# A vision tower on one core: first loads in pieces and reordered, last balancing on 128 partitions

## What was changed

Token weights and images of group 0 are loaded in three pieces, group 1's images in two, all ahead of or behind `data` and `tables` as the diff shows; the first waits of TensorE are moved to the products that use the data; VectorE's averaging kernel moves from the front into the pipeline's second step. The last balancing works on a tile of 128 partitions by 33 rows by 8 experts: 64 tokens of the first 32 images in the lower half, of the last 32 in the upper half, and the 65th token of all 64 images as a 33rd row of the lower half (ones in the upper half). TensorE spreads the gates into it by products with the identity and turns it back by others.

```diff
-              ("mean", P), ("iota_p", 1), ("iota", P), ("block_base", 1), ("ones", P),
+              ("mean", P), ("iota_p", 1), ("iota", P), ("block_base", 1), ("list_of_image", P // EXPERTS1), ("image_in_list", GI),
+              ("ones", P),
...
+        FIRST = ((0, 5, S.first0, S.first0), (5, 11, S.first1, S.first1), (11, KT, S.first2, S.x0))
+        SECOND = ((0, 9, S.second0), (9, KT, S.x1))
+        first_waits = {0: ((S.first0, 32),), 5: ((S.first1, 32),), 11: ((S.first2, 32), (S.x0, 32))}
+        second_waits = {0: ((S.second0, 16),), 9: ((S.x1, 32),)}
+
         block = ctx.enter_context(nc.Block())
 
         @block.sync
         def _(sp):
+            for k0, k1, w_done, done in FIRST:
+                sp.dma_start(w[:, k0 * DIM:k1 * DIM], A["tok_w"][:, k0 * DIM:k1 * DIM]).then_inc(w_done, 16)
+                sp.dma_start(x[0][:, k0 * GP:k1 * GP], A["x"][0][:, k0 * GP:k1 * GP]).then_inc(done, 16)
+            sp.dma_start(w[0:KREST, KT * DIM:], A["tok_w_rest"]).then_inc(S.first2, 16)
+            sp.dma_start(x[0][0:KREST, KT * GP:], A["x_rest"][0]).then_inc(S.x0, 16)
             sp.dma_start(R.data[:, :], A["data"]).then_inc(S.data_in, 16)
-            sp.dma_start(w[:, 0:KT * DIM], A["tok_w"]).then_inc(S.wmade, 16)
-            sp.dma_start(w[0:KREST, KT * DIM:], A["tok_w_rest"]).then_inc(S.wmade, 16)
+            sp.dma_start(R.tables[:, :], A["tables"]).then_inc(S.setup, 16)
+            for k0, k1, done in SECOND:
+                sp.dma_start(x[1][:, k0 * GP:k1 * GP], A["x"][1][:, k0 * GP:k1 * GP]).then_inc(done, 16)
+            sp.dma_start(x[1][0:KREST, KT * GP:], A["x_rest"][1]).then_inc(S.x1, 16)
 
             def load(g, p):
                 sp.dma_start(x[p][:, 0:KT * GP], A["x"][g]).then_inc(x_sem[p], 16)
                 sp.dma_start(x[p][0:KREST, KT * GP:], A["x_rest"][g]).then_inc(x_sem[p], 16)
 
-            load(0, 0)
-            sp.dma_start(R.tables[:, :], A["tables"]).then_inc(S.setup, 16)
-            load(1, 1)
...
             def embed(g, p, count, k0, k1):
+                pieces = {0: first_waits, 1: second_waits}[g] if isinstance(g, int) and g < 2 else {0: ((x_sem[p], 32 * count),)}
                 if k0 == 0 and k1 > 0:
-                    pe.wait_ge(x_sem[p], 32 * count)
 
                     wait_past(pe, S.ht_ready, g)
                 for k in range(k0, k1):
+                    for signal, loaded in pieces.get(k, ()):
+                        pe.wait_ge(signal, loaded)
                     rows = P if k < KT else KREST
                     mm = nc.tensor.matmul(banks[0][:, 0:GP], w[0:rows, k * DIM:(k + 1) * DIM],
...
+                if isinstance(g, int) and g == 0:
+                    pe.wait_ge(S.data_in, 16)
+                    pe.wait_ge(S.setup, 16)
+                    pe.wait_ge(S.wmade, 2)
...
-            pe.wait_ge(S.data_in, 16)
-            pe.wait_ge(S.setup, 16)
-            pe.wait_ge(S.wmade, 33)
...
-            average_kernel(nc, dve, R, (powers, square, kernel), then, S)
             dve.wait_ge(S.setup, 16)
             nc.vector.tensor_tensor(mix[:, :], D("w_post"), T("same_query"), ALU.mult)
...
-            dve.wait_ge(S.wmade, 34)
+            dve.wait_ge(S.wmade, 2)
...
+                if isinstance(g, int) and g == -2:
+                    average_kernel(nc, dve, R, (powers, square, kernel), then, S)
                 if exists(g + 3):
                     tokens(g + 3, 1 - p)
...
-        colsum, rowsum, cinv, rinv = sb("colsum", [TOKENS, E]), sb("rowsum", [TOKENS, IMAGES]), sb("cinv", [TOKENS, E]), sb("rinv", [TOKENS, IMAGES])
-        final = sb("final", [TOKENS, GI, LISTS, E])
+        ROWS = IMAGES // 2 + 1
+        tall = sb("tall", [P, ROWS, E])
+        colsum, rowsum, cinv, rinv = sb("colsum", [P, E]), sb("rowsum", [P, ROWS]), sb("cinv", [P, E]), sb("rinv", [P, ROWS])
+        last_rows = sb("last_rows", [IMAGES, LISTS, E])
...
-            over_rows = lambda a: wide(a[:, :].unsqueeze(1), [TOKENS, IMAGES, E])
+            over_rows = lambda a: wide(a[:, :].unsqueeze(1), [P, ROWS, E])
+            over_row_sums = lambda a: wide(a[:, :].unsqueeze(2), [P, ROWS, E])
             over_cols = lambda a: wide(a[:, :].unsqueeze(2), [TOKENS, IMAGES, E])
+            nc.vector.memset(tall[HALF:, ROWS - 1, :], 1.0)
             nc.vector.memset(eps[:, :], EPS * SMALL ** 2).then_inc(S.prepared, 1)
...
-            then(nc.vector.tensor_tensor(gates, gates, over_cols(rstd), ALU.mult))
+            nc.vector.tensor_tensor(gates, gates, over_cols(rstd), ALU.mult).then_inc(S.scaled, 1)
             dve.wait_ge(S.roots, 2)
             then(nc.vector.reciprocal(rstd2[:, :], sd[:, :]))
             nc.vector.scalar_tensor_tensor(out=rstd2[:, :], in0=rstd2[:, :], scalar=SMALL, in1=rstd[:, :],
                                            op0=ALU.mult, op1=ALU.mult).then_inc(S.scales, 1)
-            then(nc.vector.tensor_scalar(gates, gates, 1e-10, None, ALU.max))
+            dve.wait_ge(S.spread, 1)
+            then(nc.vector.tensor_scalar(tall[:, 0:ROWS - 1, :].rearrange("p (q l) e -> p q l e", q=GI),
+                                         banks[2][:, 0:IMAGES * E // 2].rearrange("p (l q e) -> p q l e", q=GI, e=E),
+                                         1e-10, None, ALU.max))
+            nc.vector.tensor_scalar(tall[0:HALF, ROWS - 1, :], banks[2][0:HALF, IMAGES * E // 2:(IMAGES + 2) * E // 2],
+                                    1e-10, None, ALU.max).then_inc(S.balanced, 1)
             for it in range(ITERS):
-                nc.vector.tensor_reduce(colsum[:, :], gates.rearrange("t b e -> t e b"), AX.X, ALU.add).then_inc(S.col_sum, 1)
+                dve.wait_ge(S.balanced, it + 1)
+                nc.vector.tensor_reduce(colsum[:, :], tall[:, 0:ROWS - 1, :].rearrange("p r e -> p e r"), AX.X,
+                                        ALU.add).then_inc(S.col_sum, 1)
                 dve.wait_ge(S.col_done, it + 1)
-                then(nc.vector.reciprocal(cinv[:, :], banks[0][0:TOKENS, 0:E]))
-                then(nc.vector.tensor_tensor(gates, gates, over_rows(cinv), ALU.mult))
-                then(nc.vector.tensor_reduce(rowsum[:, :], gates, AX.X, ALU.add))
+                then(nc.vector.reciprocal(cinv[:, :], banks[0][:, 0:E]))
+                then(nc.vector.tensor_tensor(tall[:, :, :], tall[:, :, :], over_rows(cinv), ALU.mult))
+                then(nc.vector.tensor_reduce(rowsum[:, :], tall[:, :, :], AX.X, ALU.add))
                 then(nc.vector.reciprocal(rinv[:, :], rowsum[:, :]))
-                if it < ITERS - 1:
-                    then(nc.vector.tensor_tensor(gates, gates, over_cols(rinv), ALU.mult))
-
-            nc.vector.tensor_tensor(final[:, :, :, :].rearrange("t q l e -> t l q e"),
-                                    gates.rearrange("t (l q) e -> t l q e", q=GI),
-                                    wide(rinv[:, :].rearrange("t (l q) -> t l q", q=GI).unsqueeze(3),
-                                         [TOKENS, LISTS, GI, E]), ALU.mult).then_inc(S.listed, 1)
+                nc.vector.tensor_tensor(tall[:, :, :], tall[:, :, :], over_row_sums(rinv), ALU.mult).then_inc(S.balanced, 1)
+            dve.wait_ge(S.balanced, ITERS + 1)
+            nc.vector.tensor_tensor(last_rows[:, :, :], wide(T("list_of_image", IMAGES).unsqueeze(2), [IMAGES, LISTS, E]),
+                                    wide(tall[0:HALF, ROWS - 1, :].unsqueeze(1), [IMAGES, LISTS, E]),
+                                    ALU.mult).then_inc(S.listed, 1)
             dve.wait_ge(S.turned, 1)
-            then(nc.vector.tensor_copy(cand[:, :], banks[1][:, 0:GT]))
+            by_place = cand[:, :].rearrange("p (q t) -> p q t", q=GI)
+            then(nc.vector.tensor_copy(by_place[:, :, 0:PATCHES],
+                                       banks[1][:, 0:GP].rearrange("p (q t) -> p q t", q=GI)))
+            then(nc.vector.tensor_copy(by_place[:, :, PATCHES], banks[1][:, GP:GP + GI]))
             then(nc.vector.max(best[:, :], cand[:, :]))
...
+            pe.wait_ge(S.scaled, 1)
+            flat = R.gates1[:, :, :].rearrange("t g n -> t (g n)")
+            for h in range(2):
+                nc.tensor.matmul(banks[2][h * HALF:(h + 1) * HALF, 0:IMAGES * E // 2], T("ident", HALF)[:, 0:HALF],
+                                 flat[0:HALF, h * IMAGES * E // 2:(h + 1) * IMAGES * E // 2], start=True, stop=True)
+            ident = R.tables[HALF:TOKENS, TABLES["ident"][0]:TABLES["ident"][0] + P]
+            for e in range(E):
+                mm = nc.tensor.matmul(banks[2][0:HALF, IMAGES * E // 2:(IMAGES + 2) * E // 2],
+                                      flat[PATCHES:TOKENS, :].rearrange("t (i e) -> t i e", e=E)[:, :, e],
+                                      ident[:, HALF - e:HALF - e + E], start=(e == 0), stop=(e == E - 1))
+            mm.then_inc(S.spread, 1)
             for it in range(ITERS):
+                pe.wait_ge(S.balanced, it + 1)
```

(25 more changed lines are left out.)

## What the kernel has to compute

```python
patches = X.reshape(B, C, 8, 28, 8, 28).transpose(0, 2, 4, 1, 3, 5).reshape(B, 64, 2352)
tokens = einsum('bpi,hi->bph', patches, W) + b           # then the class token, times pos_embed
...
def sinkhorn(gates):                                     # gates: (4160 tokens, 8 experts)
    t = log(clip(gates, 1e-10))
    for _ in range(8):
        t = t - logsumexp(t, axis=-2)                    # over all tokens, per expert
        t = t - logsumexp(t, axis=-1)                    # over the 8 experts, per token
    return exp(t)
vals, idx = top_k(transpose(sinkhorn(x @ gate_w)), 8)    # the 8 best tokens of each expert
```

## Where the time went without the edit

| what | value |
|---|---|
| measured time, median of 3 runs (lowest to highest) | 704.71 us (704.68 to 706.1) |
| the profiled execution's own time, and its span | 712.94 us, 711.0 us |
| PE, DVE, ACT, POOL busy | 575.1, 489.5, 339.7, 249.3 us |
| `data` (781.5 KB): issue to landing | 4.6 us, from 0.76 us |
| token weights (1152.0 KB), images of a group (2304.0 KB) | issued at 1.25 and 2.17 us |
| `tables` (463.5 KB): issue to landing | 11.8 us, from 3.50 us |
| averaging kernel on VectorE | 5.47 to 12.80 us |
| VectorE idle before the tokens of group 1 | 5.84 us, until 37.57 us |
| balancing, first column sum to start of the turn | 651.54 to 687.76 us |
| in an iteration: row sum, row reciprocal, column reciprocal | 0.69, 0.56, 0.22 us |
| granted TensorE clock, 651 to 711 us | 0.50 |
| share of DMA, 680 to 685 and 685 to 690 us | 0.10, 0.00 |

### One profiled run, no edit

How to read it: one execution, slowest core, us unless ns; L and a number is a source line. 1 busy time by engine, 2 the same in 40 slices (tenths; PEclk the granted TensorE clock), 3 DMA queues, 4 the chain that set the end, 5 groups by cost and what they waited for, 6 DMA issues and landing times. The chain is left out here.

```text
span 711.0 us, 20891 instructions
## 1 busy us (share of the span) xinstructions
PE 575.1 (81%) x8467; PEld 478.8 (67%) x8467; DVE 489.5 (69%) x1011; ACT 339.7 (48%) x883; POOL 249.3 (35%) x251
## 2 busy tenths in 40 slices
PE   1999999999999999877479989786799999971013
PEld 0778888888888888766275378785677777761012
DVE  4166778888878788675444557755688888945883
ACT  0013444444444444335345368812678788855710
POOL 6253444444333333340102226622355555520001
PEclk9999999999999999968789999977799999975555
DMA  9444333333333359600260096000000000001210
GB/s 370 176 169 162 117 120 134 125 137 136 136 136 136 136 164 138 79 2 5 52 189 4 1 132 110 1 2 1 2 5 0 0 0 1 3 2 53 70 28 4
DMA packets 36104, 57.46 MB, mean 81 GB/s; under 512 B 19581, under 2 KB 33005, under 8 KB 33421
## 3 DMA queue, kind: packets, MB, share of 16 engines
q1 hardware_dynamic: 35952, 56.60, 28.2%
q0 software_dynamic: 96, 0.07, 0.0%
HBM read 50.12 MB, written 6.54 MB: 80 GB/s over the span
## 5 line engine op out<-in xcount | busy, mean ns | idle before, releaser
L406 PE MATMUL a_bank<-a_x,a_tok_w 128*128 128x256 f32 (+1 forms) x608 | 150.9, 391 | 16.0 <-DVE a_ht L702 16.0
L406 PEld LDWEIGHTS a_bank<-a_x,a_tok_w 128*128 128x128 f32 (+1 forms) x608 | 113.7, 193 | 37.7 <-issue 21.2
L828 POOL TENSOR_TENSOR a_qp<-a_cosine,a_swapped 128x260 f32<-128x260 f32 x16 | 15.1, 945 | 180.4 <-DVE a_swapped L614 180.4
L131 POOL TENSOR_TENSOR a_qt<-a_qp,data 128x512 f32<-128x512 f32 x64 | 73.3, 1176 | 2.1 <-POOL a_qp L828 1.7
L289 ACT ACTIVATE a_at<-a_bank 65x256 f32<-65x256 f32 x128 | 39.0, 391 | 25.3 <-PE a_bank L266 25.3
L1274 POOL TENSOR_TENSOR base<-h_tok,bias 65x512 f32<-65x512 f32 x16 | 30.2, 1892 | 38.6 <-ACT h_tok L1257 38.6
L1655 POOL TENSOR_TENSOR b_e<-b_e,b_inv 128x585 f32<-128x585 f32 (+1 forms) x32 | 35.5, 1110 | 23.3 <-DVE b_inv L1505 23.3
L266 PE MATMUL a_bank<-a_mix,a_e 64*65 64x64 f32 x1024 | 39.1, 229 | 1.7 <-ACT a_at L289 1.5
L202 ACT ACTIVATE a_e<-a_e 128x390 f32<-128x390 f32 (+1 forms) x48 | 24.1, 510 | 34.0 <-DVE a_e L182 34.0
L153 PE MATMUL a_bank<-a_kt,a_qt 128*64 128x65 f32 x1024 | 35.7, 230 | 5.0 <-issue 3.4
L179 DVE TENSOR_REDUCE a_mx<-a_bank 128x6 f32<-128x390 f32 (+1 forms) x48 | 25.7, 535 | 19.8 <-PE a_bank L153 19.4
(11 more groups left out here) (283 smaller groups left out, 1473.7 us busy)
## 6 DMA issues: line engine op xcount, KB each, us to landing
a_x<-in_x SPq DMA_DIRECT2D x16, 2304.0 KB, 7.9
lag_rows<-a_kernel SPq DMA_DIRECT2D x1, 4192.5 KB, 40.3
lags<-lag_rows SPq DMA_DIRECT2D x1, 2112.5 KB
out<-e_plain SPq DMA_DIRECT2D x16, 130.0 KB
expert_weights<-in_w SPq DMA_DIRECT2D x2, 1024.0 KB, 13.8
lags<-lag_rows SPq DMA_DIRECT2D x1, 2047.5 KB
a_tok_w<-in_tok_w SPq DMA_DIRECT2D x1, 1152.0 KB, 6.4
base<-places SPq DMA_DIRECT2D x2, 520.0 KB
```

The lines of the kernel that those rows point to most:

```text
L131: nc.gpsimd.tensor_tensor(qt[:, b * BLOCKS * P:(b + 1) * BLOCKS * P].rearrange("p (c h i) -> p c h i", i=qb, h=HEADS), wide(by_image[:, b, ...
L406: mm = nc.tensor.matmul(banks[0][:, 0:GP], w[0:rows, k * DIM:(k + 1) * DIM], x[p][0:rows, k * GP:(k + 1) * GP], start=(k == 0), stop=(k == ...
```

## Timing with the edit

The kernel now needs 1.4% less time.

| | before | after |
|---|---|---|
| median, first comparison (executions, lowest to highest) | 704.77 us (4, 704.68 to 706.1) | 696.35 us (4, 695.32 to 697.61) |
| ratio of after to before, with its 95% interval | | 0.986 (0.9819 to 0.9902) |
| profiled execution: its own time, its span | 712.94, 711.0 us | 695.32, 693.4 us |
| tokens of group 0, group 3, group 15 written from | 27.46, 66.95, 293.51 us | 16.77, 60.80, 287.36 us |
| first pass of the last routing over the gates starts | 649.64 us | 637.59 us |

The kernel is faster by 8.4 us by the medians, half of the 16.7 us that were forecast.

What follows compares the result with a forecast made beforehand. Serial stretches at both ends were taken to bound the kernel: TensorE waiting at the start, VectorE's balancing at the end. 704.7 - 9.5 - 6.5 was given as 688.5, set to 688.0 us for a possibly better start; range 683 to 693.

Steps and rivals of the forecast that it cites:

- First loads: Program start: first piece in at some 5.5 us, all by about 11, embedding ending near 17 instead of 27.3: 10 us less.
- The averaging kernel: Pipeline's second step: about 6 us of VectorE work moves into a 5.8 us gap before the second group's tokens, charged 0.5 us.
- The balancing: Last stage on 128 partitions: shorter VectorE passes save 1.3 us per iteration, 10.5 over eight; net 6.5 us less.
- the product with ones: In each balancing iteration: the product with 128 columns of weights was to cost about 0.1 us more.
- The spreading: Before the balancing: gates spread by two wide and eight narrow products plus two evictions, about 2.7 us left after VectorE's work.
- The turn: After the balancing: nine products and two copies instead of four transposes and one copy, adding 1.3 us.
- The stores and the gather: Program end: output stores end near 682 us, gather asked for at 686, so they don't yet limit.

## Review

### Why the prediction was wrong: 688.0 us forecast, 696.35 us measured

**The cause of the gain.** The kernel is faster for two reasons. TensorE starts on the first images at 5.52 us instead of 15.97, because it no longer waits for all the images, the tables and the columns that VectorE makes from them; the first tokens come 10.7 us earlier. And an iteration of the balancing takes 3.34 us instead of 4.53. With the loads' part alone the kernel took 700.33 us, with the balancing alone 702.54, beside 706.38 before: 6.1 and 3.8 us, together 9.9. In the profiles the two are worth 7.3 to 7.8 us (5.9 to 6.2 where the clock dips near 44 us) and 5.6 us.

**First loads: right.** The embedding of group 0 was forecast to end near 17 us; its tokens are written from 16.77. The first piece let TensorE start at 5.52 us, as forecast. The last one came later than the forecast 11 us: its weights were loaded into TensorE from 12.70 after a wait of 0.4 us; but for that wait the loads, at 407 GB/s, kept ahead of TensorE. The new order and the cutting into pieces were not run apart. With whole loads in the new order TensorE would start near 12.7 us, an estimate from that row.

**The averaging kernel: wrong, and the main step that failed.** It was said to be 6 us of VectorE work that moves into a gap of 5.8 us, at a price of 0.5 us. Its price is 3.0 us (2.8 in one pair of profiles). What was not seen is who else is at work in that gap: GpSimd multiplies the queries of the group, and VectorE's small products, 0.17 us before, take 0.94 to 1.07 us there, each until a GpSimd product ends. The work grew to 9.4 us, and TensorE got the tokens of group 1 at 30.9 us. With the averaging kernel left out (zeros in its place) those tokens were written from 26.77 instead of 30.39 us and group 15's came 3.0 us earlier than with the loads' part alone. Computed in full at the front of VectorE's program, where GpSimd only fills memory, it took 6.1 us and cost nothing behind group 0. That run moved the work out of the gap as well, so it alone doesn't tell the neighbour from the place. The rows do: at the new place the same small product takes 1.02 to 1.07 us while GpSimd multiplies and 0.17 us right after, with TensorE busy. At 6.1 us the work would have ended near 27.2 us (an estimate, 21.08 + 6.1) and held up the tokens of group 1, written from 26.77 without it, by 0.4 us, close to the 0.5 us forecast; it held them up by 3.6. The new place with GpSimd's products moved away was not run. The Trainium skill, "SBUF — State Buffer", section "Who interferes with whom", says that a VectorE instruction with two SBUF inputs contends with a GpSimd instruction that reads SBUF, and not with one that only writes it. Both traces agree: 0.94 to 1.07 us beside GpSimd's multiplications, 0.17 and 0.18 us beside its fills. A copy of 16 elements a partition did wait beside a fill: it took 1.98 us before and ended at 7.86 us, as GpSimd's fill did at 7.83 (0.72 us in the run with the averaging kernel computed early).

**The balancing: right in its mechanism, a little too large.** Forecast were 1.3 us per iteration and 6.5 us net, measured 4.53 - 3.34 = 1.19 us and 5.6 net. The term that was mis-sized is the product with ones: 0.61 us with 128x128 weights, not 0.50 (0.40 before, with 65x65), 0.9 us over eight iterations. The spreading was forecast at 2.7 us on the path. Before, 1.20 us lay between the end of the scaling of the gates and the first column sum (650.34 to 651.54); now 3.86 us do (638.29 to 642.15), 2.7 more. The turn was forecast at 1.3 us: from 1.21 us (687.72 to 688.93) it went to 2.36 (668.84 to 671.20), 1.2 more.

**The rest: single executions move by more than the terms that are left.** The two terms account for 3.4 us (2.5 and 0.9) of the 8.3 us between forecast and measurement. With them put right the forecast is near 691.4 us (688.0 + 3.4), still inside the range of 683 to 693. (The sum itself, 704.7 - 9.5 - 6.5, is 688.7 and not 688.5.) The profiles give 7.3 to 7.8 us and 5.6 us, some 13 us, not 8.4. What the forecast put at nothing, without saying so, is the granted clock: where it dipped near 44 us, as in the profiled execution of the first comparison, the start lost 1.5 us more. Some 3.4 us are left. The kernel after, unchanged, measured again beside the kernel before, was 11.8 us faster (694.45 against 706.29 us, ratio 0.982, interval 0.9781 to 0.9859), and the first interval (0.9819 to 0.9902) overlaps with that one. Between the last group's tokens and the last stage's first pass over the gates, where the change alters nothing, two profiles of the kernel before took 356.1 and 352.5 us, two of the kernel after 350.2 and 351.6. Over all profiles the three with the old start took 352.3 to 356.1 us there and the five with the new one 346.9 to 351.6, so an earlier start didn't lengthen it in any; whether it shortens it, eight profiles can't tell. In the first comparison four executions of each lay within 2.3 us, which looked firmer than it was: other executions of before went from 699.3 to 710.2 us. The range of 683 to 693 us was therefore too narrow at its upper end, even for a sum with the 3.0 us in it. How much of the 3.4 us between the two comparisons is chance stays open, and with it why 696.35 us fell outside the range.

**The stores and the gather: right.** They didn't limit: the last output store was issued by 668.4 us, and DMA moved nothing from 670 to 675 us; the gather is issued after VectorE's index (675.55 us) with the same 0.84 us in front of it as before, and the path behind the pick is 22.2 us against 22.0.

### What to carry to other kernels

Before moving work into an idle gap of one engine, look at what the other engines do in that gap: a chain of small two-input VectorE operations beside GpSimd multiplications runs at GpSimd's pace, here 9.4 us for 6.1, and a copy can wait even beside a neighbour that only fills memory (1.98 us for 16 elements a partition). Work that depends only on early data is cheapest while the engines still wait for the first loads, but each load put ahead of the critical one is paid for: 781.5 KB of small weights ahead of the later pieces cost 1.9 us of the 3.0 us won. And add up a gain from stretches that repeat between executions; a difference of two whole spans (here 17.6 us) can be twice the gain.

### What the runs showed that I had not expected

- A VectorE product of 128x16 elements took 0.17 us alone or beside a GpSimd fill, and up to 1.07 us beside GpSimd products of about 1.1 us.
- The same program with the same idle of TensorE before it (1.96 and 1.97 us) ran the second group's scores at a granted clock of 1.0 in one execution and at 0.5 (1.2 GHz) in part of another: 2.09 against 3.02 us for 64 records. It moved everything behind it by 1.5 us.
- From the last embedding to the last stage two executions of one program differed by 3.7 us, while their first 293 us agreed to 0.3 us and their last 61 us to 0.1 us. The granted clock falls to 0.5 in several places of that stretch, and in other places in each execution (it was 0.50 from 310 to 320 us in the first profile of before, from 305 to 315 us in the second); that these falls make the difference was not tested by itself.
